# A graph network on one core: who prepares GpSimd's index columns, one-hots and half sums

## Chip, core and metric

The kernel runs on one core of a Trainium2 chip. The metric is the device time of one execution in microseconds (us). Five engines work side by side, each with its own instruction stream, and meet only through semaphores: PE (TensorE, matrix products; PEld is its weight load), DVE (VectorE), ACT (ScalarE), POOL (GpSimd) and SP (SyncE, which here only issues DMAs). A stream whose next instruction waits holds back everything behind it in that stream.

## What is computed

Two layers of graph attention and one layer of multi-head attention along 50,000 directed edges between 3,125 nodes with 256 features. The gather of a source row per edge, the softmax over the edges that end in one node, and the weighted sum per node are the heart of all three:

```python
# layers 1 (8 heads) and 2 (1 head)
e = jax.nn.leaky_relu(el[src] + er[dst], 0.2)
ex = jnp.exp(e - segment_max(e, dst)[dst])
a = ex / segment_sum(ex, dst)[dst]
rst = segment_sum(feat[src] * a[..., None], dst)
# layer 3 (4 heads of 64)
mod_k = K[src] + 0.2 * rel_w[edge_relations][:, None, :]
scores = jnp.einsum('ehd,ehd->eh', Q[dst], mod_k) / D ** 0.5
w = softmax of scores over the edges of one dst
agg = segment_sum(w[:, :, None] * V[src], dst)
```

Dense products with the weights, residuals and layer norms stand between them.

## The kernel before

**Tiling.** The edges are sorted by destination and cut into 416 items of 128 edges, one item for each pair of an edge tile and a block of 128 nodes that meet. Eight items are a group (`GROUP`), 52 groups in all, and four groups a turn or chunk. An edge lies on a partition. For one item, GpSimd issues one indirect DMA that fetches 128 rows of a table in HBM by a column of 128 indices (`index_slot[:, s, g]`): a gather. Rows are 264 wide in layer 1 (features and attention terms), 256 in layer 2, 512 in layer 3 (keys and values). The sum per node is a product on PE of the item's weighted rows with its one-hot matrix (destination of each edge within the block, 128 x 128), added up in PSUM.

**Stages.** `node1`, `score1`, `sum1`, `node2`, `score2`, `soft2`, `sum2`, `node3`, `score3`, `soft3`, `sum3`, `final`, one after the other; DVE, PE, ACT and SP meet at the borders. In the profile: `score1` 137 to 268 us, `sum1` to 884, `score2` 980 to 1117, `sum2` 1147 to 1715, `score3` 1830 to 2447, `sum3` 2490 to 2700. POOL does not wait at every border: it starts the gathers of layers 1 and 2 while `score1` and `score2` run, until the ring of eight slots is full (64 gathers), and does the other 352 in `sum1` and `sum2`. In layer 3 the ring has four slots and all 416 gathers lie in `score3`; SP stores the values that came with the keys to HBM, and `sum3` reads them back without gathers. All this is `gathers(n, table, name)`, called for n = 0, 1, 2.

**One group on POOL.** Before a gather, the index column is copied from the table of all indices (`src_i`) to `index_slot`. For two slots at once this is one copy of 16 columns (`indices`, L754), made one slot ahead, so that its result is waited for long after. The first eight slots of layer 1 are gathered by `loose` (L835 to L848), which copies each column singly and lets each gather wait for its own copy. `gather` waits for the slot to be free (`slot_used`, in the lists `rows_used`), counts `slot_claimed`, on which no engine waits, and issues eight gathers.

Between them POOL does work for other engines. In `sum1` and `sum2` (`hot_of`) it makes two of the eight one-hots of a group, for a group six behind the one it gathers: `hot_columns` (L784) copies two destination columns to `hot_slot`, `hot_ready` waits until PE has read the buffer (`sum_mm`, in the lists `sums_made`) and until that copy is there (`hot_known`, in the lists `sum_columns_known`), and `hot` (L791) compares. DVE makes the other six (L1842, L2087). In `score3` (`kept`) POOL adds the two halves of four of the eight products of a group (`halve`, L763), and DVE then reduces four whole products (L1727) and four half ones (L1730).

**What waits for a gather.** In `sum1`, DVE starts the logits of a chunk (L1991) when all four of its groups have landed, then weights the rows (L2094); in `sum2` it weights each group as it lands (L1850), and frees the slot. In `score3`, DVE multiplies a group when it has landed (L1741, L1749), in two halves, and frees the slot in the second.

Of the kernel before, what the change touches and what calls it, by code (L numbers as in the profile page):

```python
# [44 lines left out]
HOT_ITEMS = 2  # L45
# [53 lines left out]
def graph_layers(nc, a, out):  # L99
    ctx = ExitStack()  # L100
    with ctx:
# [228 lines left out]
        pair_halved = sem("pair_products_halved")  # L330
# [8 lines left out]
        hot_made, hot_known = sem("sum_onehots_made"), sem("sum_columns_known")  # L339
        hot_slot = sb("hot_slot", [P, 2, HOT_ITEMS])  # L340
# [78 lines left out]
        HOT_AHEAD, HOT_STAGES = 2, 2  # L419
        HALVED = GROUP // 2  # L420
# [260 lines left out]
        def _(pool):  # L681
# [62 lines left out]
            def gathers(n, table, name):  # L744
# [15 lines left out]
                def halve(u, s, g):  # L760

                    item = pair_product[:, s % 2, g, :].rearrange("p (h d) -> p h d", h=H3)
                    nc.gpsimd.tensor_tensor(item[:, :, 0:R // 2], item[:, :, 0:R // 2], item[:, :, R // 2:R],  # L763
                                            ALU.add).then_inc(pair_halved, 1)

                def multiplied(u, s):

                    pool.wait_ge(pair_read, u * (2 * SLOTS) + (2 * s + 3))

                def buffer_read(u, s):  # L770

                    if n == 0:
                        at = (0, CREDIT - 1, CREDIT + GROUP // QUAD, CREDIT + 2 * GROUP // QUAD)[s % SLOTS]
                        pool.wait_ge(sum_mm, u * (2 * CHUNK_COUNT) + (s // SLOTS * CHUNK_COUNT + at))
                    else:
                        pool.wait_ge(sum_mm, u * (ring * GROUP // QUAD) + (
                            (s - 1) * GROUP // QUAD + n * QUADS + TICKS + CREDIT))
# [22 lines left out]
                def hot_group(u, s):  # L800
                    hot_ready(u, s)
                    for k in range(HOT_ITEMS):
                        hot(s, k)
                    if not isinstance(u, int) or u * ring + s + 1 < GROUPS:
                        hot_columns(u + (s + 1) // ring, (s + 1) % ring)
# [1563 lines left out]
```

## Time and profile before

| what | value |
|---|---|
| time, median of 3 runs | 2816.68 us (2816.23 to 2816.95) |
| profiled execution: time, span | 2815.26 us, 2813.5 us |
| PE busy | 1694.1 us, 60% |
| DVE busy | 1497.1 us, 53% |
| POOL busy | 1518.5 us, 54% |
| mean granted TensorE clock | 0.72 of full speed |

The span reaches from the first to the last instruction; 1.8 us of the execution's own time lie around it. POOL's busy time counts a gather only while POOL makes it (about 1 us), not while the DMA engines move the data. What POOL does between two instructions stands as "idle before", with "issue" where nothing else in the profile accounts for it. Busy shares are means over stages with different limits, so the groups further down are taken from single stages.

### The profile page before, as it was taken

The page shows a single profiled execution, that of the slowest core. Times are in us where ns is not written, and L with a number is a line of the kernel's source. Part 1 is how long each engine was busy: PE and PEld are TensorE (multiplying, and loading weights), DVE is VectorE, ACT ScalarE, POOL GpSimd, SP SyncE. Part 2 cuts the span into 40 slices and gives each one's busy share as a digit, 9 for nine tenths or more (in the row PEclk, how much of TensorE's full clock was granted, in tenths as well). Part 3 has the DMA queues.
Part 4 walks back from the last instruction along what each step waited for, and adds up shares of the span by engine and source line. Part 5 has one row for each costly group of instructions (what it writes and reads, how often), then busy time and mean ns, then how long its engine had stood idle before and what let it go on. Part 6 is the DMA issues. An engine that isn't in the chain of part 4 may idle for free.

```text
span 2813.5 us, 31424 instructions
## 1 busy us (share of the span) xinstructions
PE 1694.1 (60%) x7573; PEld 1199.0 (43%) x7574; DVE 1497.1 (53%) x2438; ACT 406.0 (14%) x809; POOL 1518.5 (54%) x1929
## 2 busy tenths in 40 slices
PE   3834454544437844445545557947777777669965
PEld 1423333433325544333333334435555554457743
DVE  3245563645545378422222226635555555679978
ACT  0100000000001200000000002433333334210112
POOL 0084677777760084477777771078888888400000
PEclk8855676776768955676676678967777777679965
DMA  0364233333320264233222331299999999667611
GB/s 25 104 140 101 72 88 87 90 87 87 88 79 28 79 172 132 62 88 87 86 86 86 88 86 41 99 283 291 305 289 303 290 300 298 226 221 270 239 34 59
DMA packets 217765, 399.04 MB, mean 142 GB/s; under 512 B 32450, under 2 KB 154491, under 8 KB 211067
## 3 DMA queue, kind: packets, MB, share of 16 engines
q0 software_dynamic: 73216, 219.89, 26.1%
q1 hardware_dynamic: 144507, 178.71, 21.2%
q14 instruction: 31, 0.25, 0.0%
q8 instruction: 11, 0.18, 0.0%
HBM read 327.27 MB, written 71.20 MB: 142 GB/s over the span
## 4 chain that ended last, share of the span: by engine, by line
POOL 41%; PE 19%; issue 18%; DVE 12%; DMA 8%; SPq 1%; POOLq 1%; ACT 0%; DVEq 0%; ACTq 0%
POOL row_space L825 34%; DMA arena<-rows_block_dst 6%; PE ps L1071 5%; POOL arena L791 4%; POOL arena L763 3%; PE ps L1232 3%; DVE arena L1850 2%; PE ps L948 2%; PE ps L1209 2%; DMA row_space<-tab_kv,index_slot 1%; PE ps L1158 1%; DVE arena L1653 1%; PE ps L1253 1%; PE ps L1085 1%; DVE arena L1741 1%
## 5 line engine op out<-in xcount | busy, mean ns | idle before, releaser
L825 POOL DMA_INDIRECT row_space<-tab_feat,index_slot x768 | 776.7, 1011 | 300.9 <-issue 227.5
L1071 PE MATMUL ps<-arena 128*128 128x257 f32 (+1 forms) x1664 | 499.6, 466 | 282.3 <-POOL arena L791 242.4
L1071 PEld LDWEIGHTS ps<-arena 128*128 128x128 f32 x1664 | 380.4, 236 | 401.4 <-issue 329.1
L825 POOL DMA_INDIRECT row_space<-tab_kv,index_slot x416 | 397.8, 956 | 99.1 <-issue 97.1
L1158 PE MATMUL ps<-arena 128*128 128x265 f32 x832 | 269.6, 486 | 149.9 <-POOL arena L791 62.8
L1842 DVE TENSOR_TENSOR arena<-ps,block_dst 128x768 f32<-128x768 f32 (+1 forms) x104 | 113.5, 1091 | 418.6 <-PE ps L1071 414.2
L1021 PE MATMUL ps<-acc,arena 128*128 x832 | 319.5, 551 | 0.0
L1158 PEld LDWEIGHTS ps<-arena 128*128 128x128 f32 x832 | 193.7, 242 | 211.0 <-issue 170.0
L1021 PEld LDWEIGHTS ps<-acc,arena 128*128 128x128 f32 x832 | 217.7, 274 | 45.9
L1850 DVE TENSOR_TENSOR arena<-row_space,ps 128x2048 f32<-128x2048 f32 x104 | 236.9, 2277 | 0.0
L1350 ACT COPY acc<-ps 128x265 f32<-128x265 f32 (+2 forms) x75 | 28.2, 377 | 1332.6 <-PE ps L1071 736.6
L1015 PE MATMUL ps<-rel_stack,arena 128*128 128x64 bf16 x416 | 92.3, 222 | 177.8 <-DVE arena L1749 163.5
L791 POOL TENSOR_SCALAR arena<-iota_free,hot_slot 128x128 f32<-128x128 f32 x208 | 132.5, 639 | 52.3 <-PE ps L1158 34.4
L1730 DVE TENSOR_REDUCE scores<-arena 128x512 f32 (+1 forms) x52 | 35.7, 687 | 231.1 <-POOL arena L763 231.1
L1741 DVE TENSOR_TENSOR arena<-row_space,ps 128x1024 f32<-128x1024 f32 x104 | 126.7, 1218 | 32.8 <-PE ps L1021 18.3
L1015 PEld LDWEIGHTS ps<-rel_stack,arena 128*128 128x128 bf16 x416 | 43.9, 105 | 225.3 <-DVE arena L1749 190.5
L754 POOL COPY index_slot<-src_i 128x16 int32 (+1 forms) x74 | 15.4, 208 | 223.9 <-SPq L430 223.9
L1749 DVE TENSOR_TENSOR arena<-arena,ps 128x1024 f32<-128x1024 f32 x104 | 127.0, 1221 | 9.6 <-DVE arena L1741 5.4
L2094 DVE TENSOR_TENSOR arena<-row_space,ps 128x2048 f32<-128x2048 f32 x52 | 118.5, 2278 | 6.9 <-PE ps L1141 6.9
L1991 DVE TENSOR_TENSOR arena<-row_space,scores 128x256 f32<-128x256 f32 x13 | 7.7, 595 | 212.5 <-DMA row_space<-tab_feat,index_slot 212.5
L1408 ACT ACTIVATE arena<-arena,minus_type_no 128x1024 bf16<-128x1024 uint8 x52 | 59.7, 1147 | 371.6 <-PE ps L1021 334.8
L987 PE MATMUL ps<-el_parts,arena 128*128 128x25 bf16 x1248 | 61.4, 183 | 82.8 <-DVE arena L1653 80.7
(321 smaller groups left out, 2428.5 us busy)
## 6 DMA issues: line engine op xcount, KB each, us to landing
item_v<-row_space SPq DMA_DIRECT2D x52, 1024.0 KB, 7.7
row_space<-item_v SPq DMA_DIRECT2D x52, 1024.0 KB, 4.8
arena<-rows_block_dst SPq DMA_DIRECT2D x156, 128.0 KB
row_space<-tab_feat,index_slot POOLq DMA_INDIRECT x832
arena<-rows_src_low SPq DMA_DIRECT2D x52, 128.0 KB
arena<-rows_type SPq DMA_DIRECT2D x52, 128.0 KB
row_space<-tab_kv,index_slot POOLq DMA_INDIRECT x416
arena<-in_x_t SPq DMA_DIRECT2D x50, 128.0 KB, 2.2
```

Of the source, the lines that this page charges most:

```text
L763: nc.gpsimd.tensor_tensor(item[:, :, 0:R // 2], item[:, :, 0:R // 2], item[:, :, R // 2:R], ALU.add).then_inc(pair_halved, 1)
L791: nc.gpsimd.tensor_scalar(onehot[:, s % 2, GROUP - HOT_ITEMS + k, :], iota_free[:, 0:P], hot_slot[:, s % 2, k:k + 1], None, ALU.is_equal). ...
L825: nc.gpsimd.indirect_dma_start(rows_of_slot(s)[:, g, :], None, table, bass.IndirectOffsetOnAxis(ap=index_slot[:, s, g:g + 1], axis=0),).th ...
L1015: nc.tensor.matmul(relation, type_onehot[:, s % 2, e], rel_stack[:, 0, :], start=True, stop=False)
L1021: last = nc.tensor.matmul(ps[:, bank, at:at + D], query_onehot[:, s % 2, g * P:(g + 1) * P], query[:, bass.ds(bs[g], 1), :].rearrange("p a ...
L1071: last = nc.tensor.matmul(ps[:, SUM_BANKS:2 * SUM_BANKS][:, bass.ds(bs[g], 1), 0:width].rearrange("p a d -> p (a d)"), onehot[:, s % 2, g, ...
L1158: last = nc.tensor.matmul(ps[:, SUM_BANKS:2 * SUM_BANKS][:, bass.ds(banks[s % 2 * GROUP + g], 1), 0:AW].rearrange("p a d -> p (a d)"), one ...
L1741: then(vec.tensor_tensor(pair_product[:, z, items, :].rearrange("p i (h d) -> p i h d", h=H3), kv_rows[:, s, items, 0:D].rearrange("p i (h ...
L1749: vec.tensor_tensor(pair_product[:, z, items, :], pair_product[:, z, items, :], ps[:, 2 * half:2 * half + 2, :].rearrange("p q (i d) -> p ...
L1842: vec.tensor_tensor(onehot[:, z, 0:m], ps[:, SHARE_BANK:SHARE_BANK + 1, IOTA_AT:IOTA_AT + P].broadcast_to([P, m, P]), block_dst[:, bass.ds ...
L1850: vec.tensor_tensor(weighted[:, z, :, 0:D].rearrange("p i (h d) -> p i h d", h=heads), row_slots[s].rearrange("p i (h d) -> p i h d", h=he ...
L2094: vec.tensor_tensor(weighted[:, z, :, 0:D].rearrange("p i (h d) -> p i h d", h=H1), wide_rows[:, half * SLOTS + g, :, 0:D].rearrange("p i ...
```

## The change

POOL makes no one-hots and no half sums any more. DVE makes all eight one-hots of a group in `sum1` and `sum2` and reduces eight whole products in `score3`, the reduce of one group now between the two halves of the next. PE no longer waits for POOL's one-hots. Every index column is copied singly, in all three gathering stages: `gather` copies column g for even g, waits for that copy, counts `slot_claimed`, gathers g, copies column g+3 (or column 1 of the next slot), and gathers g+1, whose column was copied two gathers earlier. `landed` waits for the previous gathers from the next slot's columns before one of them is overwritten. `loose` is gone.

```diff
...
-        HOT_AHEAD, HOT_STAGES = 2, 2
-        HALVED = GROUP // 2
...
-                def indices(u, s):
-
-                    for k in (s, s + 1):
-
-                        pool.wait_ge(gathered[k], u * (16 * GROUP) + (uses(n, k) * 16 * GROUP))
+                def index(u, s, g):
+
                     nc.gpsimd.tensor_copy(
-                        index_slot[:, s:s + 2].rearrange("p s g -> p (s g)"),
-                        src_i[:, bass.ds(u * (ring * GROUP) + s * GROUP, 2 * GROUP)]).then_inc(pool_step, 1)
+                        index_slot[:, s, g:g + 1],
+                        src_i[:, bass.ds(u * (ring * GROUP) + (s * GROUP + g), 1)]).then_inc(pool_step, 1)
+
+                def landed(u, s):
+
+                    pool.wait_ge(gathered[s], u * (16 * GROUP) + (uses(n, s) * 16 * GROUP))
 
                 rows_of_slot = {0: lambda s: wide_rows[:, s], 1: lambda s: row_slots[s], 2: lambda s: kv_rows[:, s]}[n]
-                def halve(u, s, g):
-
-                    item = pair_product[:, s % 2, g, :].rearrange("p (h d) -> p h d", h=H3)
-                    nc.gpsimd.tensor_tensor(item[:, :, 0:R // 2], item[:, :, 0:R // 2], item[:, :, R // 2:R],
...
-                def hot_columns(u, s):
-
-                    if not (isinstance(u, int) and u == 0 and s < HOT_AHEAD):
-
-                        pool.wait_ge(hot_made, u * (ring * HOT_ITEMS) + (s - 1 + n * GROUPS) * HOT_ITEMS)
-                    nc.gpsimd.tensor_copy(
-                        hot_slot[:, s % 2],
-                        block_dst[:, bass.ds(u * (ring * GROUP) + (s * GROUP + GROUP - HOT_ITEMS), HOT_ITEMS)],
-                    ).then_inc(hot_known, 1)
-
-                def hot(s, k):
-
-                    nc.gpsimd.tensor_scalar(
-                        onehot[:, s % 2, GROUP - HOT_ITEMS + k, :], iota_free[:, 0:P], hot_slot[:, s % 2, k:k + 1], None,
-                        ALU.is_equal).then_inc(hot_made, 1)
-
-                def hot_ready(u, s):
-                    if not (isinstance(u, int) and u == 0 and s < HOT_AHEAD):
-                        buffer_read(u, s)
-                    pool.wait_ge(hot_known, u * ring + (s + 1 + n * GROUPS))
...
-                def gather(u, s, ends, kept=False, hot_of=None):
-                    if s % 2 == 0:
-
-                        pool.wait_ge(pool_step, u * (ring // 2) + (s // 2 + 1 + step.n))
-                    elif not ends:
-
-                        indices(u + (s + 1) // ring, (s + 1) % ring)
-
+                def gather(u, s, ends, kept=False):
+
+                    ahead = u + (s + 1) // ring, (s + 1) % ring
                     pool.wait_ge(slot_used[s], u + (uses(n, s) + 1))
+                    if not ends:
+                        landed(*ahead)
                     if kept:
                         pool.wait_ge(values_stored[s], u * 16)
-
-                    if kept:
-                        multiplied(u - 1, s)
-                    if hot_of:
-                        hot_ready(*hot_of)
-                    pool.sem_inc(slot_claimed, 1)
                     for g in range(GROUP):
+                        if g % 2 == 0:
+                            index(u, s, g)
+                            pool.wait_ge(pool_step, u * (ring * GROUP) + (s * GROUP + g + 2 + step.n))
+                            pool.sem_inc(slot_claimed, 1)
                         nc.gpsimd.indirect_dma_start(
                             rows_of_slot(s)[:, g, :], None, table,
                             bass.IndirectOffsetOnAxis(ap=index_slot[:, s, g:g + 1], axis=0),
                         ).then_inc(gathered[s], 16)
-                        if hot_of and g % (GROUP // HOT_ITEMS) == GROUP // HOT_ITEMS - 1:
-                            hot(hot_of[1], g // (GROUP // HOT_ITEMS))
-                            if g == GROUP - 1:
-                                hot_columns(hot_of[0] + (hot_of[1] + 1) // ring, (hot_of[1] + 1) % ring)
-                        if kept and g % 2:
-                            halve(u - 1, s, g // 2)
...
-                if n == 0:
-                    for s in range(ring):
-                        loose(s)
-                    step.add(-ring // 2)
-                    indices(1, 0)
...
+                landed(0, 0)
+                index(0, 0, 1)
+                if n == 2:
                     for s in range(ring):
+                else:
+                    with nc.gpsimd.Fori(0, turns) as u:
+                        for s in range(ring):
+                            gather(u, s, False)
...
+                    gather(turns, s, s + 1 == rest, n == 2)
+                step.add(ITEMS)
...
-                            if g == GROUP - HOT_ITEMS and n < HOT_STAGES:
-                                pe.wait_ge(hot_made, u * (SLOTS * HOT_ITEMS) + ((s + 1 + n * GROUPS) * HOT_ITEMS))
...
                 def reduce_scores(u, s):
 
-                    whole = pair_product[:, s % 2].rearrange("p i (h d) -> p i h d", h=H3)
-                    dve.wait_ge(pair_read, u * (2 * SLOTS) + (2 * s + 4))
-                    vec.tensor_reduce(by_item(H3)[:, bass.ds(u * STEP + s * GROUP + HALVED, GROUP - HALVED), :],
-                                      whole[:, HALVED:GROUP], AX.X, ALU.add)
-                    dve.wait_ge(pair_halved, u * (SLOTS * HALVED) + (s + 1) * HALVED)
-                    then(vec.tensor_reduce(by_item(H3)[:, bass.ds(u * STEP + s * GROUP, HALVED), :],
-                                           whole[:, 0:HALVED, :, 0:R // 2], AX.X, ALU.add))
-                    all_but(0)
-                def multiply(u, s):
+                    vec.tensor_reduce(by_item(H3)[:, bass.ds(u * STEP + s * GROUP, GROUP), :],
+                                      pair_product[:, s % 2].rearrange("p i (h d) -> p i h d", h=H3), AX.X, ALU.add)
+                def multiply(u, s, reduce_before):
...
+                        if half == 0 and reduce_before:
+                            reduce_scores(*reduce_before)
+                    return u, s
...
+                        if before:
+
+                            dve.wait_ge(pair_read, u * (2 * SLOTS) + (2 * s + 2))
+                        before = multiply(u, s, before)
...
@@ -2083,10 +1982,9 @@
                     if not (isinstance(c, int) and c == 0 and g == 0):
 
                         dve.wait_ge(sum_mm, c * CHUNK_COUNT + (0, CREDIT - 1, CREDIT + GROUP // QUAD, CREDIT + 2 * GROUP // QUAD)[g])
-                    m = GROUP - HOT_ITEMS
                     vec.tensor_tensor(
-                        onehot[:, z, 0:m], ps[:, SHARE_BANK:SHARE_BANK + 1, IOTA_AT:IOTA_AT + P].broadcast_to([P, m, P]),
-                        block_dst[:, bass.ds(c * CHUNK + g * GROUP, m)].unsqueeze(2).broadcast_to([P, m, P]),
+                        onehot[:, z], ps[:, SHARE_BANK:SHARE_BANK + 1, IOTA_AT:IOTA_AT + P].broadcast_to([P, GROUP, P]),
+                        block_dst[:, bass.ds(c * CHUNK + g * GROUP, GROUP)].unsqueeze(2).broadcast_to([P, GROUP, P]),
                         ALU.is_equal)
...
```

The lists below show how the instructions stand. They leave out instructions that only wait or count; what such a one waits for stands at the next row.

POOL before, one slot of the loop of `sum1`, from the copy of two destination columns (L784) to the second one-hot (L791):

```order
L784 COPY hot_slot<-block_dst 128x2
L810 REGISTER_ALU
L774 REGISTER_ALU [waits rows_used2,pool_step]
L798 REGISTER_ALU [waits sums_made]
L825 DMA row_space<-tab_feat,index_slot 128x264 [waits sum_columns_known]
L825 DMA row_space<-tab_feat,index_slot 128x264 x3
L791 TENSOR_SCALAR arena<-iota_free,hot_slot 128x128
L825 DMA row_space<-tab_feat,index_slot 128x264 x4
L791 TENSOR_SCALAR arena<-iota_free,hot_slot 128x128
```

The first gather stands behind a wait for a copy, once in eight gathers; in the built program that wait and the count of `slot_claimed` are one instruction ahead of the gather.

POOL after, the same loop, the first four gathers of a slot and the copies between them (L745 is the copy, L768 the gather):

```order
L745 ISA [waits rows_gathered2,rows_used1]
L745 COPY index_slot<-src_i 128x1
L766 REGISTER_ALU
L768 DMA row_space<-tab_feat,index_slot 128x264 [waits pool_step]
L745 ISA
L745 COPY index_slot<-src_i 128x1
L768 DMA row_space<-tab_feat,index_slot 128x264
L745 ISA
L745 COPY index_slot<-src_i 128x1
L766 REGISTER_ALU
L768 DMA row_space<-tab_feat,index_slot 128x264 [waits pool_step]
```

The same kind of wait, again one instruction with the count, now stands ahead of gathers 0, 2, 4 and 6; the one-hots are gone, and seven more copies stand between the gathers.

POOL before, the loop of `score3`, from the first half sum of a slot (L763) to the copy of 16 columns (L754):

```order
L763 TENSOR_TENSOR arena<-arena 128x4x32
L825 DMA row_space<-tab_kv,index_slot 128x512 x2
L763 TENSOR_TENSOR arena<-arena 128x4x32
L825 DMA row_space<-tab_kv,index_slot 128x512 x2
L763 TENSOR_TENSOR arena<-arena 128x4x32
L825 DMA row_space<-tab_kv,index_slot 128x512 x2
L763 TENSOR_TENSOR arena<-arena 128x4x32
L753 ISA
L754 ISA [waits rows_gathered3,rows_gathered2]
L754 COPY index_slot<-src_i 128x16
```

POOL after, the first gathers of a slot of the same loop:

```order
L745 ISA [waits values_stored2,rows_gathered3,rows_used2]
L745 COPY index_slot<-src_i 128x1
L766 REGISTER_ALU
L768 DMA row_space<-tab_kv,index_slot 128x512 [waits pool_step]
L745 ISA
L745 COPY index_slot<-src_i 128x1
L768 DMA row_space<-tab_kv,index_slot 128x512
L745 ISA
```

The half sums are gone; no gather before waited for a copy just made, and now every second one does.

## Rows read from the trace of the kernel before

**Rows 1.** The page's chain of work that ended last, by engine.
```profile
POOL 41%; PE 19%; issue 18%; DVE 12%; DMA 8%; SPq 1%; POOLq 1%; ACT 0%; DVEq 0%; ACTq 0%
```

**Rows 2.** Groups of POOL, 290 to 836 us: busy, mean ns | idle before.
```profile
L825 POOL DMA_INDIRECT row_space<-tab_feat,index_slot x352 | 346.8, 985 | 147.0 <-issue 104.5 <-PE ps L1158 24.2 <-POOL hot_slot L784 18.4
```

**Rows 3.** The same for POOL in `sum2` (1150 to 1700 us).
```profile
L825 POOL DMA_INDIRECT row_space<-tab_feat,index_slot x352 | 341.6, 971 | 134.4 <-issue 104.8 <-POOL hot_slot L784 18.3 <-PE ps L1071 11.3
```

**Rows 4.** The same for POOL in the loop of `score3` (1871 to 2423 us).
```profile
L825 POOL DMA_INDIRECT row_space<-tab_kv,index_slot x385 | 368.3, 957 | 89.5 <-issue 88.4 <-DMA row_space<-tab_kv,index_slot 1.1
```

**Rows 5.** Timeline of POOL in `sum2`: start, duration, instruction [idle before <-releaser].
```profile
1410.96 1.04 POOL L825 DMA_INDIRECT row_space<-tab_feat,index_slot  x1 [0.69 <-issue]
...
1421.97 0.19 POOL L784 COPY hot_slot<-block_dst 128x2 f32 x1
1422.98 1.04 POOL L825 DMA_INDIRECT row_space<-tab_feat,index_slot  x1 [0.81 <-POOL hot_slot L784]
```

**Rows 6.** Instructions of line 784: who waited for its copy (us, times).
```profile
  POOL row_space L825: 36.6, 44
```

**Rows 7.** Timeline of POOL in `score1`: a gather that itself holds the wait.
```profile
140.34 0.97 POOL L845 DMA_INDIRECT row_space<-tab_feat,index_slot  x1 [0.27 <-POOL index_slot L841]
```

**Rows 8.** Timeline of POOL, first gathers of `score3`.
```profile
1831.20 1.04 POOL L825 DMA_INDIRECT row_space<-tab_kv,index_slot  x1 [0.84 <-POOL index_slot L754]
...
1840.98 0.21 POOL L754 COPY index_slot<-src_i 128x16 int32<-128x16 int32 x1
1841.35 0.98 POOL L825 DMA_INDIRECT row_space<-tab_kv,index_slot  x1 [0.16 <-POOL index_slot L754]
```

**Rows 9.** Groups of POOL in `score1` (137 to 242.4 us).
```profile
L845 POOL DMA_INDIRECT row_space<-tab_feat,index_slot x64 | 70.1, 1095 | 17.7 <-POOL index_slot L841 17.7
```

**Rows 10.** Groups of POOL in `score2` (980 to 1090 us).
```profile
L825 POOL DMA_INDIRECT row_space<-tab_feat,index_slot x64 | 88.3, 1379 | 19.5 <-issue 18.1 <-POOL index_slot L754 1.3
```

**Rows 11.** Timeline of POOL, first and last gather after the prefetch of `sum1`.
```profile
294.15 1.04 POOL L825 DMA_INDIRECT row_space<-tab_feat,index_slot  x1 [22.11 <-PE ps L1158]
...
833.28 0.95 POOL L825 DMA_INDIRECT row_space<-tab_feat,index_slot  x1 [0.30 <-issue]
```

**Rows 12.** Timeline of DVE, start and end of `sum1`.
```profile
285.05 2.29 DVE L2094 TENSOR_TENSOR arena<-row_space,ps 128x2048 f32<-128x2048 f32 x1
287.80 0.58 DVE L1991 TENSOR_TENSOR arena<-row_space,scores 128x256 f32<-128x256 f32 x1
...
837.25 0.60 DVE L1991 TENSOR_TENSOR arena<-row_space,scores 128x256 f32<-128x256 f32 x1 [20.03 <-DMA row_space<-tab_feat,index_slot]
```

**Rows 13.** Timeline of `sum2`: DVE's first group, POOL's first and last gather, PE's end.
```profile
1146.55 0.96 DVE L1842 TENSOR_TENSOR arena<-ps,block_dst 128x768 f32<-128x768 f32 x1 [1.68 <-ACT ps L1336]
1147.43 2.28 DVE L1850 TENSOR_TENSOR arena<-row_space,ps 128x2048 f32<-128x2048 f32 x1
1156.96 1.04 POOL L825 DMA_INDIRECT row_space<-tab_feat,index_slot  x1 [10.12 <-PE ps L1071]
...
1687.56 0.95 POOL L825 DMA_INDIRECT row_space<-tab_feat,index_slot  x1 [0.30 <-issue]
1699.71 14.92 PE L1071 MATMUL ps<-arena 128*128 128x257 f32 x65
```

**Rows 14.** Timeline of POOL and DVE, end of `score3`.
```profile
2421.81 0.95 POOL L825 DMA_INDIRECT row_space<-tab_kv,index_slot  x1 [0.30 <-issue]
...
2441.24 1.21 DVE L1741 TENSOR_TENSOR arena<-row_space,ps 128x1024 f32<-128x1024 f32 x1
2445.58 1.22 DVE L1727 TENSOR_REDUCE scores<-arena 128x16 f32<-128x1024 f32 x1
2446.72 0.68 DVE L1730 TENSOR_REDUCE scores<-arena 128x16 f32<-128x512 f32 x1
```

**Rows 15.** Groups of DVE in `sum3` (2490 to 2700 us), where it makes eight one-hots.
```profile
L1842 DVE TENSOR_TENSOR arena<-ps,block_dst 128x1024 f32<-128x1024 f32 x51 | 62.4, 1224 | 18.3 <-PE ps L1071 18.3
```

**Rows 16.** Busy time of the engines in `score3`; at the end PEclk, DMA share, GB/s.
```profile
1875.00:2423.00 548.00, 398.42 (x1502) 276.14 (x1503) 310.91 (x282) 207.20 (x190) 456.07 (x596) 0.71 0.96 297
```

More of the change, by code:

```diff
@@ L44 @@
 H1, H2, H3 = 8, 1, 4
-HOT_ITEMS = 2
 UB = 5
@@ L795, in hot_ready @@
-                def hot_ready(u, s):
-                    if not (isinstance(u, int) and u == 0 and s < HOT_AHEAD):
-                        buffer_read(u, s)
-                    pool.wait_ge(hot_known, u * ring + (s + 1 + n * GROUPS))
[L800 to L805, printed above, removed]
@@ L828, in gather @@
                         ).then_inc(gathered[s], 16)
-                        if hot_of and g % (GROUP // HOT_ITEMS) == GROUP // HOT_ITEMS - 1:
-                            hot(hot_of[1], g // (GROUP // HOT_ITEMS))
-                            if g == GROUP - 1:
-                                hot_columns(hot_of[0] + (hot_of[1] + 1) // ring, (hot_of[1] + 1) % ring)
-                        if kept and g % 2:
-                            halve(u - 1, s, g // 2)
-                def loose(s):
-                    pool.wait_ge(slot_used[s], uses(n, s) + 1)
-                    pool.sem_inc(slot_claimed, 1)
-                    for g in range(GROUP):
-                        nc.gpsimd.tensor_copy(index_slot[:, s, g:g + 1],
-                                              src_i[:, s * GROUP + g:s * GROUP + g + 1]).then_inc(pool_step, 1)
-                        step.add()
-                        pool.wait_ge(pool_step, step.n)
-                        nc.gpsimd.indirect_dma_start(
-                            rows_of_slot(s)[:, g, :], None, table,
-                            bass.IndirectOffsetOnAxis(ap=index_slot[:, s, g:g + 1], axis=0),
-                        ).then_inc(gathered[s], 16)
@@ L850, in gathers @@
-                if n == 0:
-                    for s in range(ring):
-                        loose(s)
-                    step.add(-ring // 2)
-                    indices(1, 0)
-                else:
-                    indices(0, 0)
-                if n < HOT_STAGES:
-                    for s in range(ring if n else 0):
-                        gather(0, s, False)
-                    for o in ("pe", "dve"):
-                        pool.wait_ge(phase[o], STAGES.index(("sum1", "sum2")[n]))
-                    hot_columns(0, 0)
-                    for s in range(HOT_AHEAD):
-                        hot_group(0, s)
-                    with nc.gpsimd.Fori(0, turns - 1) as u:
-                        for s in range(ring):
-                            gather(u + 1, s, False, False, (u + (s + HOT_AHEAD) // ring, (s + HOT_AHEAD) % ring))
-                else:
+                        if g % 2 == 0:
+                            if g + 3 < GROUP:
+                                index(u, s, g + 3)
+                            elif not ends:
+                                index(*ahead, 1)
@@ L873, in gathers @@
                             gather(u + 1, s, False, True)
+                else:
+                    with nc.gpsimd.Fori(0, turns) as u:
+                        for s in range(ring):
+                            gather(u, s, False)
                 for s in range(rest):
-                    gather(turns, s, s + 1 == rest, n == 2,
-                           (turns - 1 + (s + HOT_AHEAD) // ring, (s + HOT_AHEAD) % ring) if n < HOT_STAGES else None)
-                if n < HOT_STAGES:
-                    for j in range((turns - 1) * ring + rest + HOT_AHEAD, GROUPS):
-                        hot_group(j // ring, j % ring)
-                if n == 2:
-                    for s in range(ring):
-                        multiplied(TURNS - 1, s)
-                        for g in range(HALVED):
-                            halve(TURNS - 1, s, g)
-                step.add(GROUPS // 2)
+                    gather(turns, s, s + 1 == rest, n == 2)
+                step.add(ITEMS)
             gathers(0, tab_feat1, "node1")
@@ L1751, in multiply @@
                                           ALU.mult).then_inc(pair_read, 1)
+                        if half == 0 and reduce_before:
+                            reduce_scores(*reduce_before)
+                    return u, s
                 def turn(u, first):
+                    before = None if first else (u - 1, SLOTS - 1)
                     for s in range(SLOTS):
-                        if s >= 2:
-                            reduce_scores(u, s - 2)
-                        elif not first:
-                            reduce_scores(u - 1, s - 2 + SLOTS)
-                        multiply(u, s)
-                step.enter(0, 3 * SLOTS - 2)
+                        if before:
+                            dve.wait_ge(pair_read, u * (2 * SLOTS) + (2 * s + 2))
+                        before = multiply(u, s, before)
+                step.enter(0, 2 * SLOTS)
                 turn(0, True)
@@ L1765, in pair_scores @@
                 with vec.Fori(0, TURNS - 1) as u:
-                    step.enter(u, 3 * SLOTS)
+                    step.enter(u, 2 * SLOTS)
                     turn(u + 1, False)
                     step.leave(TURNS - 1)
-                for s in (SLOTS - 2, SLOTS - 1):
-                    reduce_scores(TURNS - 1, s)
+                dve.wait_ge(pair_read, 2 * GROUPS + 2)
+                reduce_scores(TURNS - 1, SLOTS - 1)
                 did(vec.memset(chunk_col[:, 0:1], 0.0))
```

19 lines of the change are left out of this document (2 added, 17 removed).

## Prediction

> **What bounds the kernel now.** I read the chain of waits first: POOL holds 41% of it, more than any other engine, though its busy share is only 54% [rows 1]. So POOL bounds some stages and is idle in others. The groups by line in single stages say which. In `sum1`, `sum2` and `score3` the costliest POOL group is the gather, and its idle time goes almost wholly to "issue": 104.5 of 147.0 us in `sum1`, of which 24.2 us wait for PE (22.1 us of that at the start), 104.8 of 134.4 us in `sum2`, 88.4 of 89.5 us in `score3` [rows 2 to 4]. POOL is hardly ever held up by another engine there: a group takes what its own instructions take. From the first to the last gather that is (833.28 + 0.95 - 294.15) / 44 = 12.27 us in `sum1` [rows 11], (1687.56 + 0.95 - 1156.96) / 44 = 12.08 us in `sum2` [rows 13], and (2421.81 + 0.95 - 1831.20) / 52 = 11.38 us in `score3` [rows 8, 14]. DVE waits for it: 20.03 us before the last chunk of `sum1` [rows 12]. So POOL's time for one group, times 44 + 44 + 52 = 140 groups, is what the change is priced by.
>
> **What a gather costs by what stands ahead of it.** The timeline gives four cases. Straight behind another gather, 0.30 us of issue and 0.95 us of making it [rows 11]. Behind a copy that nobody waits for, a gap of 0.16 and 0.98 us: the copy lies mostly in the issue gap [rows 8]. Behind a copy of its own that the gather instruction itself waits for, 0.27 and 0.97 us [rows 7]. And behind a copy that a separate wait-and-count instruction waits for, 0.81 and 1.04 us [rows 5]: 44 gathers waited so, 36.6 us in all, 0.83 us each [rows 6], and at the start of `score3` it is 0.84 us [rows 8]. It is the last case that the change multiplies: the wait with the count of `slot_claimed` stands as its own instruction ahead of gathers 0, 2, 4, 6. As I read these rows, a gather that the instruction stream has not reached while the wait blocks must still be prepared after it, some 0.55 us (0.83 - 0.27); one that holds the wait itself is prepared meanwhile.
>
> **The change, part by part.** A pair of gathers costs POOL: copy 0.19 (length as in [rows 5]), gap 0.83, gather 1.04, copy 0.21, gap 0.16, gather 0.98: 3.41 us, so 13.64 us a group. This holds removals and additions in one: the two one-hots, the two-column copy, the half sums and the 16-column copy are gone from the group, eight single copies and four blocked waits are in it. The gap of a blocked wait inside this new loop is not in the trace; its bounds are 0.27 us [rows 7] and 0.84 us [rows 8], and I take 0.83, because [rows 5, 6] have the same instructions in the same order, behind a copy, in a loop. The 0.69 us of the other gathers of that kind [rows 5] is measured from a second, later copy, so it is no lower end for this one.
>
> `sum1`. POOL no longer waits for PE before the first gather past the prefetch, only for DVE to free slot 0: 285.05 + 2.29 us [rows 12], plus 0.27 us because DVE now makes eight one-hots (1.22 us [rows 15] instead of 0.96 [rows 13]). From 287.6 us, 44 groups of 13.64 + 0.11 (gathers average 985 ns here against 971 in `sum2`, eight of them [rows 2, 3]) end at 892.6 us; before, 834.2. Behind the last gather DVE goes through the last logits and seven groups as before, each 0.27 us longer: +1.9. Together +60.3 us.
>
> `sum2`. From 1147.43 + 2.28 + 0.27 = 1150.0 us, 44 groups end at 1750.1. Before, POOL's one-hots ran six groups behind its gathers, and after the last gather PE worked on until 1714.6 [rows 13]. Now a group needs nothing of POOL but its gathers, and the consumers (DVE 1.22 + 2.28 us a group [rows 13, 15]) keep up with 13.6 us: what is left is the landing, 837.25 - 834.23 = 3.0 us [rows 11, 12], the weighting, 2.3 us, and 16 products at 14.92 / 65 us, 3.7 us [rows 13]. End 1759.1: +44.5 us.
>
> `score3`. All 52 groups lie in it, the first four included, which cost no half sums before. From 1830.2 us they end at 2539.5; then 3 to 4 us to land, and DVE's last group: four products of 1.21, the previous reduce and its own, two times 1.22 each [rows 14], 9.7 us. End 2553 instead of 2446.72 + 0.68 = 2447.4 [rows 14]: +105.6 us.
>
> Costed at nothing: the 64 gathers beside `score1` and `score2`. They become 32 x 3.41 = 109 us plus what DVE's work there stretches them by (a mean of 1095 instead of 970 ns in `score1`, 1379 instead of 971 in `score2` [rows 3, 7, 9, 10]), 117 and 135 us, before any stretch of the copies. They begin at 138 and 980 us and must be done by 287.6 and 1150; `sum1`'s second chunk, which needs all eight groups, is read at 287.80 [rows 12]. Some 30 us are spare in each; once they are used up, every microsecond more is one of the time. DVE's longer reduces (two of 1.22 for one of 1.22 and one of 0.68) fit: a group is then about 7.3 us of DVE against 13.6 of POOL. POOL's half sums were the wait of DVE's second reduce; what comes late next is the landed group. Layer 3's DMA engines, 0.96 busy now [rows 16], get easier work, not harder. `landed` waits for gathers three or more groups old: nothing, while the DMA engines keep up.
>
> Sum: 60.3 + 44.5 + 105.6 = 210.4 us on the profiled execution's 2815.26 us: 3025.7 us. The median lies 1.4 us above that execution, so 3027 us, 7.5% slower.
>
> **Rivals.** *The wait is cheap.* If the separate wait costs what a gather's own wait costs (0.27 and 0.97 us [rows 7]), a pair is 2.78 us and a group 11.12: POOL is faster in every stage, since one-hots and half sums are gone. `sum1` 287.6 + 44 x 11.23 = 781.7 (-52.5, +1.9), `sum2` 1639.3 + 9.0 = 1648.3 (-66.3), `score3` 1830.2 + 578.2 + 13.5 = 2421.9 (-25.5, where 0.96 of 11.42 us a group is the floor that the DMA engines set). That is -142 us, 2674 us. It decides where the gap is under 0.83 - 210 / (4 x 140) = 0.45 us. Of the trace, only [rows 7] speak for it. The Trainium skill speaks for it too: "Advanced Engine Details and Errata", section "Sequencer Loop", has engine instructions read and queued while a control instruction still executes; by that the gather would stand ready behind the wait, and the time would be this rival's 2674 us. The trace does not agree at the place it shows: 0.83 us, 44 times [rows 6]. Chance 0.10.
>
> *The wait costs half as much* in a loop with less around it than in [rows 5]: 0.5 us, a group 12.3 us, 140 x 1.32 = 185 us less than forecast, 2842 us. No row has it; it lies between the two kinds. Chance 0.07.
>
> *DVE stretches the copies and gathers.* Eight short copies a group could be held up by DVE as in `score1`, 125 ns a gather [rows 7, 9]; with as much for the copies, 2 us a group, 280 us more: 3307 us. Against it: in the three stages gathers average 957 to 985 ns [rows 2 to 4], with DVE at work. Chance 0.04.
>
> **How the numbers follow.** Forecast 0.79. Its own range: a gap 0.1 us lower or higher is 56 us; one more register instruction ahead of each copy, if it shows at 0.05 us, 56 us: 2960 to 3120. To reach 8 in 10 I widen it a little towards the second rival: 2930 to 3120. What differs by under 0.2% (5.6 us) can't be told from no change in this measurement; only a gap within 0.01 us of 0.45 gives that, so 0.02. Faster by more: the first rival, 0.10. Slower: 0.88.
>
> **What would show it.** In the profile after, the gathers should fall in two kinds, half behind a gap of 0.8 and 1.04 us long, half behind 0.16 and 0.98; the first gathers of two groups in mid-`sum2` 13.6 us apart; POOL's last gathers of the three stages some 58, 62 and 117 us later within their stage than now; DVE waiting for landed gathers in all three. Wrong would be: a gap near 0.3 us behind the waited copies; POOL waiting for freed slots (then a consumer bounds); or gathers well over 1 us in mid-stage.

## The result

The time after is 2986.27 us (median of 8 runs, 2982.53 to 2987.64) against 2815.79 us of the kernel before (8 runs): a ratio of 1.0605, 95% interval 1.0593 to 1.0616. The change makes the kernel 6% slower, 170.5 us. The forecast was 3027 us: right in sign and mechanism, 41 us too much.

### The profile after

The profiled execution spans 2984.0 us, 170.5 more than before. First the chain of waits that ended last, by engine:

```profile
POOL 35%; issue 33%; PE 12%; DVE 10%; DMA 7%; POOLq 2%; SPq 1%; DVEq 0%; ACT 0%; ACTq 0%
```

Against [rows 1], "issue" went from 18% to 33%, and POOL's share fell: the path still runs through POOL's stream, but more of it is POOL doing nothing (between 1400 and 1500 us, in `sum2`, the chain is 43% "issue" and the rest POOL). POOL's busy time over the span is nearly unchanged (1518.5 us before, 1515.7 after).

POOL's gathers in `sum1`, `sum2` and `score3`, from three stretches of the groups by line (the second holds ten gathers that lie ahead of `sum2`); behind the second bar stands the idle time just before them:

```profile
L768 POOL DMA_INDIRECT row_space<-tab_feat,index_slot x344 | 338.3, 983 | 171.0 <-POOL index_slot L745 139.8 <-issue 31.2
...
L768 POOL DMA_INDIRECT row_space<-tab_feat,index_slot x362 | 351.9, 972 | 179.0 <-POOL index_slot L745 146.5 <-issue 32.5
...
L768 POOL DMA_INDIRECT row_space<-tab_kv,index_slot x416 | 404.2, 972 | 208.3 <-POOL index_slot L745 168.4 <-issue 39.9
```

In [rows 2 to 4] the idle time was mostly "issue", 0.30 us for each gather in `sum1` and `sum2` and 0.23 us in `score3`. Now it is the wait for the index copy of line 745: over the whole execution 505.0 us, 622 times, 0.81 us each. Mid-`sum2`, the timeline of POOL (start, duration, instruction, idle before):

```profile
1410.13 0.19 POOL L745 COPY index_slot<-src_i 128x1 int32 x1
1411.14 0.97 POOL L768 DMA_INDIRECT row_space<-tab_feat,index_slot  x1 [0.82 <-POOL index_slot L745]
1412.12 0.19 POOL L745 COPY index_slot<-src_i 128x1 int32 x1
1412.47 0.97 POOL L768 DMA_INDIRECT row_space<-tab_feat,index_slot  x1 [0.15 <-issue]
1413.45 0.19 POOL L745 COPY index_slot<-src_i 128x1 int32 x1
```

One pair is 1413.45 - 1410.13 = 3.32 us. The gathers fall in two kinds, half behind 0.81 us and half behind 0.15 us, where the kernel before had one wait for a fresh copy in a group of `sum1` and `sum2` [rows 5], and none in the loop of `score3` [rows 4]. The ends of the stages, from timelines of POOL, DVE and PE:

```profile
285.71 0.84 POOL L745 COPY index_slot<-src_i 128x1 int32 x1 [24.90 <-DVE arena L1992]
...
879.08 0.95 POOL L768 DMA_INDIRECT row_space<-tab_feat,index_slot  x1 [0.30 <-issue]
882.84 0.60 DVE L1890 TENSOR_TENSOR arena<-row_space,scores 128x256 f32<-128x256 f32 x1 [24.29 <-DMA row_space<-tab_feat,index_slot]
...
1194.26 2.28 DVE L1749 TENSOR_TENSOR arena<-row_space,ps 128x2048 f32<-128x2048 f32 x1
...
1788.44 6.24 PE L976 MATMUL ps<-arena 128*128 128x257 f32 x16 [7.69 <-DVE arena L1753]
...
2615.92 2.29 DVE L1628 TENSOR_REDUCE scores<-arena 128x32 f32<-128x2048 f32 x1
```

| stage | what ends or begins | before | after | later by | in the stage | forecast |
|---|---|---|---|---|---|---|
| `sum1` | first weighting of `sum2` | 1147.43 [rows 13] | 1194.26 | 46.8 | +46.8 | +60.3 |
| `sum2` | end of PE's products | 1714.63 [rows 13] | 1794.68 | 80.1 | +33.2 | +44.5 |
| `score3` | end of the last reduce | 2447.40 [rows 14] | 2618.21 | 170.8 | +90.8 | +105.6 |

All of the difference lies in these three stages. DVE waits 24.29 us for landed rows before the last chunk of `sum1`, 20.03 before [rows 12].

### The profile page after: what moved, and what is told of

Read it like the earlier page. It is cut to its first block, busy times and chain, and to the rows that moved or that the text cites. A ratio compares the mean times of both kernels' runs of the same rounds, so it can differ in the third digit from the quotient of the medians.

```text
span 2984.0 us, 33332 instructions
## 1 busy us (share of the span) xinstructions
PE 1675.4 (56%) x7573; PEld 1193.0 (40%) x7574; DVE 1538.8 (52%) x2386; ACT 406.1 (14%) x809; POOL 1515.7 (51%) x2519
## 4 chain that ended last, share of the span: by engine, by line
POOL 35%; issue 33%; PE 12%; DVE 10%; DMA 7%; POOLq 2%; SPq 1%; DVEq 0%; ACT 0%; ACTq 0%
POOL row_space L768 27%; POOL index_slot L745 7%; DMA arena<-rows_block_dst 6%; PE ps L976 3%; DVE arena L1749 2%; PE ps L855 2%; PE ps L1112 2%; DVE arena L1556 1%; PE ps L1156 1%; POOLq L745 1%; PE ps L1114 1%; DVE arena L1792 1%; PE ps L1061 1%; PE ps L990 1%; PE ps L847 1%
## 5 line engine op out<-in xcount | busy, mean ns | idle before, releaser
L768 POOL DMA_INDIRECT row_space<-tab_feat,index_slot x832 | 831.8, 1000 | 413.2 <-POOL index_slot L745 336.6
L976 PE MATMUL ps<-arena 128*128 128x257 f32 (+1 forms) x1664 | 479.9, 455 | 336.0 <-DVE arena L1753 336.0
L976 PEld LDWEIGHTS ps<-arena 128*128 128x128 f32 x1664 | 377.1, 232 | 438.8 <-issue 365.2
L745 POOL COPY index_slot<-src_i 128x1 int32 (+1 forms) x1248 | 275.3, 221 | 465.3 <-SPq L424 404.8
L768 POOL DMA_INDIRECT row_space<-tab_kv,index_slot x416 | 404.2, 972 | 208.3 <-POOL index_slot L745 168.4
L928 PE MATMUL ps<-acc,arena 128*128 x832 | 334.4, 571 | 0.0
L1061 PE MATMUL ps<-arena 128*128 128x265 f32 x832 | 247.5, 460 | 102.6 <-DVE arena L1996 53.0
L928 PEld LDWEIGHTS ps<-acc,arena 128*128 128x128 f32 x832 | 228.0, 287 | 50.0
L1061 PEld LDWEIGHTS ps<-arena 128*128 128x128 f32 x832 | 186.8, 231 | 152.5 <-issue 112.3
L1741 DVE TENSOR_TENSOR arena<-ps,block_dst 128x1024 f32<-128x1024 f32 x104 | 126.9, 1221 | 29.7 <-PE ps L976 25.4
L1027 PE MATMUL ps<-ident,arena 128*128 128x128 f32 x26 | 8.8, 440 | 222.6 <-DVE arena L1893 222.6
L1628 DVE TENSOR_REDUCE scores<-arena 128x2048 f32 (+1 forms) x52 | 118.5, 2280 | 0.0
```

The source lines that it names most:

```text
L745: nc.gpsimd.tensor_copy(index_slot[:, s, g:g + 1], src_i[:, bass.ds(u * (ring * GROUP) + (s * GROUP + g), 1)]).then_inc(pool_step, 1)
L768: nc.gpsimd.indirect_dma_start(rows_of_slot(s)[:, g, :], None, table, bass.IndirectOffsetOnAxis(ap=index_slot[:, s, g:g + 1], axis=0),).th ...
L928: last = nc.tensor.matmul(ps[:, bank, at:at + D], query_onehot[:, s % 2, g * P:(g + 1) * P], query[:, bass.ds(bs[g], 1), :].rearrange("p a ...
L976: last = nc.tensor.matmul(ps[:, SUM_BANKS:2 * SUM_BANKS][:, bass.ds(bs[g], 1), 0:width].rearrange("p a d -> p (a d)"), onehot[:, s % 2, g, ...
L1061: last = nc.tensor.matmul(ps[:, SUM_BANKS:2 * SUM_BANKS][:, bass.ds(banks[s % 2 * GROUP + g], 1), 0:AW].rearrange("p a d -> p (a d)"), one ...
L1628: vec.tensor_reduce(by_item(H3)[:, bass.ds(u * STEP + s * GROUP, GROUP), :], pair_product[:, s % 2].rearrange("p i (h d) -> p i h d", h=H3 ...
```

## Experiments

The theory: what costs is a wait that is an instruction of its own and still blocks when POOL comes to it; the gather behind it then starts some 0.55 us later than one that holds the wait itself. The rivals are in the expectations, and the diffs are shortened to the lines that matter. "After" is 2986 us throughout, and ratios are against the kernel before the change.

### The same instructions, waiting for older copies

```diff
     if g % 2 == 0:
-        index(u, s, g)
         pool.wait_ge(pool_step, ...)      # value unchanged
         pool.sem_inc(slot_claimed, 1)
     gather g
-    if g % 2 == 0: index(u, s, g + 3)     # or column 1 of the next slot
+    index(u, s, g + 3)                    # every g; or column g - 5 of the next slot
```

> Every index column is copied three gathers ahead instead of the even ones just before their gather. Copies (8 a group), waits and counts (4 a group, the same separate instruction) and their places between the gathers stay as in the changed kernel; only what is waited for is now two copies old. Theory (a blocked separate wait costs the gather behind it some 0.55 us): the gap ahead of every gather falls to about 0.16 us, a pair to 0.19 + 0.15 + 0.97 twice = 2.64 us, a group to 10.6 instead of 13.3; score3 then stands near what its DMA engines need (0.96 x 11.42 = 11.0 us a group). 44 x 2.8 + 44 x 2.7 + 52 x 2.2 = 356 us less than 2986: 2630 us (2600 to 2690). Rival 1 (the eight copies cost, not the wait): no change, 2986 us. Rival 2 (the wait-and-count instruction costs as much whether it blocks or not): the gap stays 0.4 to 0.8 us, 2780 to 2986 us.

Measured 2612.5 us, ratio 0.928 (0.927 to 0.930). POOL in `sum2`:

```profile
1403.13 0.19 POOL L745 COPY index_slot<-src_i 128x1 int32 x1
1403.47 0.97 POOL L767 DMA_INDIRECT row_space<-tab_feat,index_slot  x1 [0.15 <-POOL index_slot L745]
1404.45 0.19 POOL L745 COPY index_slot<-src_i 128x1 int32 x1
1404.80 0.97 POOL L767 DMA_INDIRECT row_space<-tab_feat,index_slot  x1 [0.15 <-issue]
```

Both gathers now stand behind 0.15 us. Eight copies and four wait-and-count instructions are still in every group; 374 us are gone. So it is the blocking that costs these 374 us, and not the copies (rival 1) or the extra instruction by itself (rival 2). Copies and unblocked waits are not free: against `give_back` below, which has one copy of 16 columns for two groups, 2612.5 - 2529.3 = 83 us are left for them.

### Twice as many blocked waits

```diff
-    if not ends: landed(*ahead)
...
-    if g % 2 == 0:
-        index(u, s, g)
-        wait for it; count
+    index(u, s, g)
+    wait for it; count
     gather g
-    if g % 2 == 0: index(u, s, g + 3)     # or column 1 of the next slot
```

> Every gather, not every second one, is preceded by the copy of its own column and a wait for it: eight copies a group as before, eight blocked waits instead of four. Theory: a pair becomes 2 x (0.19 + 0.82 + 0.97) = 3.96 us and a group 15.9, 2.6 us more in 140 groups: 364 us more than 2986, 3350 us (3310 to 3390). Rival 1 (the copies cost, not the wait): the number of copies is the same, 2986 us. Rival 3 (beyond four waits a group other work of the stages bounds): under 3250 us.

Measured 3377.1 us, ratio 1.200 (1.198 to 1.202).

```profile
1400.13 0.19 POOL L745 COPY index_slot<-src_i 128x1 int32 x1
1401.13 0.97 POOL L765 DMA_INDIRECT row_space<-tab_feat,index_slot  x1 [0.81 <-POOL index_slot L745]
1402.11 0.19 POOL L745 COPY index_slot<-src_i 128x1 int32 x1
```

None, four and eight blocked waits in a group give 2612, 2986 and 3377 us: 374 us for the first four and 391 for the next, 0.67 and 0.70 us for each of the 560 waits in the three stages. The price adds up; no other work hid part of it. The 27 us over the expectation are partly longer gaps at regular places, such as one of 2.41 us a turn in `sum2`, where after has one of 1.02 (see the end).

### Giving back alone

```diff
-    index(u, s, g); wait; count           # per column, in every second gather
+    if s % 2 == 0: wait for the copy made one slot ahead
+    else: indices(next two slots)         # 16 columns, as before the change
```

> Only the giving back of one-hots and half sums: the index columns are copied 16 at a time, one slot ahead, as before the change. Theory (giving back is a gain, all the loss is the waits): a group is eight gathers at 0.95 + 0.30 us, with one copy 10.1 us, 44 x 10.2, 44 x 10.1 and 52 x 11.0 (what the DMA engines need) instead of 13.49, 13.32 and 13.34: 145 + 142 + 122 = 409 us less than 2986, 2577 us (2550 to 2640), some 8% under the kernel before the change. Rival (DVE, with eight one-hots and eight whole products a group, is late and takes back the gain): not under 2780 us, with DVE busy over 90% in sum1 or score3.

Measured 2529.3 us, ratio 0.898 (0.897 to 0.900), the fastest kernel of this study. POOL at the change of a slot pair in `score3`, and the windows of the same stage:

```profile
1692.23 0.95 POOL L767 DMA_INDIRECT row_space<-tab_kv,index_slot  x1 [0.30 <-issue]
1693.18 0.21 POOL L748 COPY index_slot<-src_i 128x16 int32 x1
1693.55 0.97 POOL L767 DMA_INDIRECT row_space<-tab_kv,index_slot  x1 [0.16 <-issue]
```

```profile
1670.00:2130.00 460.00, 342.48 (x1473) 243.14 (x1472) 320.98 (x230) 201.21 (x184) 351.71 (x390) 0.81 1.00 340
```

The change without its single copies, that is the giving back of one-hots and half sums, was worth 287 us; the change spent that and 170 us more, 457 us: 374 on blocked waits (`early_copies`) and 83 on single copies and the waits that don't block. DVE takes the work without becoming the bound: it is busy for 320.98 of 460 us in `score3` and for 345 of 535 us in `sum1` (285 to 820 us), so the rival falls. The miss of 48 us is a size in `score3`: the 52 gather groups go from 1622.24 to 2145.12 us, 10.06 us each, not the 11.0 us that were read from a DMA share of 0.96 [rows 16]. The DMA engines move 340 GB/s here, 297 before: a busy share of 0.96 was no floor. POOL still sets the pace at a share of 1.00, since no gap ahead of a gather is over 0.32 us in the loop.

### Who holds the wait

```diff
# layer 2, loop written out; in turns 0, 2, 4 and 6:
+    pool.sem_inc(slot_claimed, 1)
     index(u, s, g)
     pool.wait_ge(pool_step, ...)
-    pool.sem_inc(slot_claimed, 1)
     gather g                              # now holds the wait itself
```

> Only layer 2, its loop written out so that waits are for constants. In every second turn (eight groups) the count of slot_claimed stands ahead of the copy, and the gather itself holds the wait for its copy; in the other turns all is as in the changed kernel. Nothing else differs. Theory (what costs is that the wait is an instruction of its own, with the gather unread behind it): in sum2 the gaps are 0.27 us in turns 2, 4 and 6 and 0.81 us in turns 1, 3 and 5; 20 groups of 11.1 instead of 13.3 us, 44 us less than 2986: 2942 us. Rival (a gather costs 0.8 us behind any copy that has just been waited for): 0.8 us in all turns, 2986 us.

Measured 2937.0 us, ratio 1.043 (1.041 to 1.045). Where a turn of the old kind meets one of the new:

```profile
1299.71 0.97 POOL L772 DMA_INDIRECT row_space<-tab_feat,index_slot  x1 [0.81 <-POOL index_slot L745]
...
1302.02 0.19 POOL L745 COPY index_slot<-src_i 128x1 int32<-128x1 int32 x1
1302.48 0.97 POOL L772 DMA_INDIRECT row_space<-tab_feat,index_slot  x1 [0.27 <-POOL index_slot L745]
...
1304.79 0.19 POOL L745 COPY index_slot<-src_i 128x1 int32<-128x1 int32 x1
```

The copy is equally fresh and equally waited for; the gap is 0.81 us when an instruction ahead of the gather waits, 0.27 us when the gather does. The difference of 0.54 us is that of the theory (POOL's stretch in `sum2` is 44.5 us shorter than in after), and the place where the count of `slot_claimed` stands decides between them. The old turns wait for constants here and still show 0.81 us, so a register in the wait isn't the cause. Gathers that hold a wait for a register's value, as the two other layers' loops would need, were not tried.

### What is late behind a blocked wait

```diff
     if g % 2 == 0:
         index(u, s, g); wait; count
+        index(u, s, g + 3)
     gather g
-    if g % 2 == 0: index(u, s, g + 3)
```

> The copy that stands behind an even gather (column g+3) is moved ahead of it, behind the blocked wait: copy g, wait and count, copy g+3, gather g, gather g+1. The same instructions, the same waits. Theory (the wait lets go at once, and it is the gather that is prepared only then, some 0.55 us): the second copy starts about 0.17 us behind the first and lies inside the gather's 0.81 us; the second gather stands straight behind a gather (0.30 and 0.95 us). A pair is 0.19 + 0.82 + 0.97 + 0.30 + 0.95 = 3.23 us instead of 3.31, 560 pairs: some 45 us less than 2986, 2941 us (2920 to 2970). Rival (whatever stands behind a blocked wait starts 0.8 us late): the copy starts 0.8 us late and the gather 0.15 us behind it, a pair is 0.19 + 0.81 + 0.19 + 0.15 + 0.97 + 0.30 + 0.95 = 3.56 us: 140 us more, 3126 us.

Measured 3002.3 us, ratio 1.066 (1.065 to 1.068): 61 us over the expectation, a miss, though far from the rival.

```profile
1400.40 0.20 POOL L745 COPY index_slot<-src_i 128x1 int32 x1
1400.84 0.18 POOL L745 COPY index_slot<-src_i 128x1 int32 x1 [0.24 <-POOL index_slot L745]
1401.52 0.97 POOL L772 DMA_INDIRECT row_space<-tab_feat,index_slot  x1 [0.50 <-issue]
1402.79 0.95 POOL L772 DMA_INDIRECT row_space<-tab_feat,index_slot  x1 [0.30 <-issue]
1403.75 0.19 POOL L745 COPY index_slot<-src_i 128x1 int32 x1
```

A copy behind the blocked wait starts 0.24 us after the copy it waits for: POOL itself is awake, and the rival falls. But the gather does not get ready beside that copy for nothing. It starts 1401.52 - 1400.60 = 0.92 us after the waited copy, not 0.81, so a pair is 3.35 us, 0.04 more than in after: 560 x 0.04 = 22 us, of which 16 were measured. The two instructions seem to be taken up one after the other; what happens inside those 0.5 us no row shows.

### Where the 1.04 us came from

```diff
# layer 2 only
     if g % 2 == 0:
+        if g == 0: one-hot into spare      # 128 x 128, read by nobody
+        if g == 4: half sum in spare
         index(u, s, g); wait; count
     gather g
```

> The changed kernel with idle work on GpSimd in layer 2 alone: ahead of the copy for gather 0 of a group a one-hot (128 x 128, like the ones given back), ahead of the copy for gather 4 a half sum (128 x 128, like the ones given back), both into a spare tile that nobody reads. It asks why the gather behind a blocked wait took 1.04 us before the change and 0.97 us after. Theory (the first gather after a one-hot is longer, with whatever stands between them): gather 0 takes 1.04 us, gathers 2, 4 and 6 take 0.97 us. Rival 1 (any arithmetic on GpSimd does it): gathers 0 and 4 both take 1.04 us. Rival 2 (it belonged to something else in the program): all 0.97 us. The time: 44 groups with 0.62 + 0.47 us of idle work and some 0.07 us, 51 us more than 2986: 3037 us (3025 to 3055); the eight groups ahead of sum2 lie in POOL's spare time.

Measured 3037.0 us, ratio 1.079 (1.077 to 1.081).

```profile
1403.74 0.97 POOL L782 DMA_INDIRECT row_space<-tab_feat,index_slot  x1 [0.15 <-issue]
1404.74 0.46 POOL L777 TENSOR_TENSOR spare<-spare 128x128 f32<-128x128 f32 x1
1405.14 0.18 POOL L748 COPY index_slot<-src_i 128x1 int32 x1
1406.13 0.99 POOL L782 DMA_INDIRECT row_space<-tab_feat,index_slot  x1 [0.81 <-POOL index_slot L748]
...
1411.80 0.62 POOL L771 TENSOR_SCALAR spare<-iota_free,part_no 128x128 f32<-128x128 f32 x1
1412.37 0.18 POOL L748 COPY index_slot<-src_i 128x1 int32 x1
1413.37 1.04 POOL L782 DMA_INDIRECT row_space<-tab_feat,index_slot  x1 [0.82 <-POOL index_slot L748]
```

The first gather after a one-hot takes 1.04 us, the one after a half sum 0.99, and gathers 2 and 6 of a group take 0.97, with the same wait ahead of all four. So the length that [rows 5, 8] show belonged to the one-hot that stood ahead, not to the wait. The first gather of `score3` fits: with POOL's last one-hots of `sum2` before it, it takes 1.04 us [rows 8]; in after (at 1910.84 us) and in `give_back` (1623.26), which have none, 0.97 us.

### The same price in the kernel before

```diff
 # kernel before, gather(): the two columns for the next group's one-hots
     hot(hot_of[1], g // (GROUP // HOT_ITEMS))
-    if g == GROUP - 1:
+    if g < GROUP - 1:
         hot_columns(next group)
```

> The kernel before the change with one edit: the two destination columns for the next group's one-hots are copied behind the first one-hot of a group instead of behind the second, so that the wait for them, ahead of the next group's first gather, is for a copy four gathers old. Theory (the price of a blocked wait holds in this code too): the 0.94 us from the second one-hot to the next gather shrink to some 0.17 us, the copy costs 0.19 us at its new place: 0.58 us in 88 groups of sum1 and sum2, 51 us less than 2816: 2765 us (2750 to 2785). Rival (the gap is what a group's first gather costs, with its several waits): 2816 us. The first gather of a group keeps its 1.03 us if that comes from the one-hot ahead of it.

Measured 2770.5 us, ratio 0.984 (0.982 to 0.985): 45 us less by moving one copy four gathers forward.

```profile
1413.55 0.62 POOL L791 TENSOR_SCALAR arena<-iota_free,hot_slot 128x128 f32<-128x128 f32 x1
1414.34 1.03 POOL L825 DMA_INDIRECT row_space<-tab_feat,index_slot  x1 [0.17 <-POOL arena L791]
...
1418.19 0.95 POOL L825 DMA_INDIRECT row_space<-tab_feat,index_slot  x1 [0.30 <-issue]
1419.18 0.62 POOL L791 TENSOR_SCALAR arena<-iota_free,hot_slot 128x128 f32<-128x128 f32 x1
1419.76 0.18 POOL L784 COPY hot_slot<-block_dst 128x2 f32 x1
1420.10 1.05 POOL L825 DMA_INDIRECT row_space<-tab_feat,index_slot  x1 [0.17 <-POOL hot_slot L784]
```

The gather at 1414.34 is the first of its group: it stands 0.17 us behind the second one-hot, where the wait for the fresh copy stood before [rows 5]. No gather waits 0.8 us for this copy any more, so the rival falls; the gather after a one-hot still takes 1.03 to 1.05 us.

## Why the prediction was right, and by how much not

**What bounds.** Right: POOL's instructions per group set all three stages, before and after, so that 140 groups could be priced one by one. `give_back` shows it from the other side: with fewer POOL instructions `score3` shrinks to 10.06 us a group, and `sum2` to (1495.99 - 1054.30) / 44 = 10.04.

**The gap of a blocked wait.** Right: 0.83 us taken, 0.81 us measured on average, 622 times. The reading that a gather holding its own wait would be cheap is shown by `own_wait` (0.27 us), and that the blocking makes the gap by `early_copies` (0.15 us). Of the rivals, *the wait is cheap* is refuted where it was placed; had the gathers held their waits themselves, its price would have been right: a pair of such gathers is 1304.79 - 1302.02 = 2.77 us in `own_wait`, 2.78 by its sum. The Trainium skill, "Perfetto Trace Analysis", section "DMA Instruction — SWDGE (GPSIMD)", lets a DMA of GpSimd be decoded and pushed into a wait queue before it waits for its semaphores. That agrees with the 0.27 us of the gather that waits there itself. The rule of the Trainium skill that was weighed with that rival ("Advanced Engine Details and Errata", section "Sequencer Loop") would let the gather be queued behind another instruction's wait as well. With 0.81 us there beside 0.27, the runs show no such gain for a gather; whether it stood in a queue meanwhile, no row shows.

**The mis-sized term: the length of the gather.** The term "gather 1.04" in the pair of 3.41 us was mis-sized. It was read from [rows 5, 8], where a one-hot stood ahead on POOL; the change takes those away, and `spare_work` brings them back with the 1.04 us. Measured 0.97: 0.07 x 560 = 39 us. The second copy, the two gaps and the second gather were each 0.01 to 0.02 us high. Together a pair is 3.31 to 3.32 us, 0.09 to 0.10 less, which is 50 to 56 us; some 17 us came back as longer gaps at regular places (below), which the sum did not have. The balance, 33 to 39 us, is about the miss on the profiled execution: 210.4 forecast, 170.5 measured. Two errors of opposite sign met here: the missing gaps hid part of the overpriced pair, and that is luck.

**By stage.** The groups last (880.03 - 286.55) / 44 = 13.49, (1782.96 - 1196.80) / 44 = 13.32 and (2605.11 - 1909.73) / 52 = 13.37 us, against 13.75, 13.64 and 13.64 forecast: 11, 14 and 14 us, where the stages fell short by 13.5, 11.3 and 14.8. In `sum1` POOL also began 1.9 us earlier than forecast (285.71 against 287.6), and in `sum2` the work behind the last gather took 1794.68 - 1782.96 = 11.7 us, not 9.0.

**Costed at nothing.** The gathers beside `score1` and `score2` stayed hidden: POOL waits 24.90 us (in the row above) and 25.26 us for DVE to free the first slot, close to the 30 us that were spare. `every_wait` used most of that (7.4 and 6.1 us left). DVE's longer reduces cost nothing, as `give_back` confirms at a still faster pace.

**DVE stretches the copies.** Refuted where it would have counted: in mid-stage a copy is 0.19 us and a gather 0.97 us. Beside `score1` and `score2` copies take 0.33 and 0.51 us and gathers 1.06 and 1.22 us on average (137 to 250 and 1020 to 1150 us), and there it is hidden; that DVE is the cause was not tried.

**A number that would have been wrong.** The first rival's floor of 0.96 x 11.42 us for `score3` is refuted by `give_back` (10.06 us).

## What to carry to other kernels

A wait on POOL for something that POOL made just before costs the gather behind it about 0.5 us more when it is an instruction of its own: make the awaited copy a few instructions earlier, so that the wait is met when the stream comes to it, or let the gather itself hold the wait, with nothing (such as a count) that splits it off. Price a change by rows that agree in everything that stands ahead, not only in the operation and its wait; and split a change into its parts before judging it, since here a gain of 287 us lay under a loss of 457, of which 374 were blocked waits.

## What was not expected

**A gather is longer after a one-hot.** In `spare_work` it takes 1.03 to 1.05 us behind a 128 x 128 compare on POOL, even with a copy and a wait between, against 0.97 us; behind a half sum of the same size 0.99 to 1.00 us. No row says why.

**Regular gaps where the stream is blocked.** In after, one gap a turn is 1.02 us instead of 0.15 (in `sum1` and `sum2` each five, 107 us apart), and in `score3` four of 1.77 us, one in three turns. The kernel before has five of 1.03 us in each of `sum1` and `sum2`, where 0.30 is usual. With twice the blocked waits they are 2.41 us in `sum2`; `early_copies` and `give_back` have none in `sum2`, nor has the kernel before with the early columns (`early_copies` has four of 1.10 us in `score3`). It isn't the loop alone: in `own_wait`, where layer 2's loop is written out, `sum2` has five of 0.94 to 1.12 us, all in the turns whose waits block. What POOL does in these gaps no row shows.

**A copy between two gathers is almost free.** Gather to gather is 1.25 us without a copy between (0.95 + 0.30), and 1.33 with one (0.97 + 0.19 + 0.15 and twice 0.01): 0.08 us for a copy of 0.19, since most of it lies in the gap that is there anyway. For the 1120 single copies of the three stages that would be some 90 us, close to the 83 us between `early_copies` and `give_back`.
